# A fused FFN, linear attention and FFN kernel: W2's load, the statistics' stores, TensorE's fillers and row 1's routing in the first phase

## What was changed

W2's four loads follow the two stores of x directly on the sync engine's queue, and the two stores of row 0's statistics are issued by ScalarE, after its first six copies. TensorE gets 24 fillers instead of 10 before the first turn of phase 0, and 3 more between each of the first three turns and its up. Row 1's powers on GpSimd move from visits 1 and 2 to 3 and 4, and so do the gathers that go without the rest before them. HOT0 is 5 instead of 4, so that row 1's routing, its tiles on GpSimd and its first gathers (FIRST0) come a visit later.

```diff
-        HOT0, HOT1 = 4, 8
+        HOT0, HOT1 = 5, 8
         FIRST0, FIRST1 = HOT0 + 4, HOT1 + 4
...
+        def store_stats(eng, b, h):
+            lo, hi = h * T // 2, (h + 1) * T // 2
+            need(eng, ln0["rstd"], 2 * b + h)
+            eng.dma_start(rows0_v[b][:, lo:hi, D:RW], MR0[b][:, lo:hi, :]).then_inc(s_rows0[b], 16)
...
# sync engine
             store_x(0, 0)
             store_x(0, 1)
-            store_stats(0, 0)
-            store_stats(0, 1)
             for e in range(NE):
                 load_w2(e)
...
                 if ph == 0 and v in (7, 8):
-                    store_stats(1, v - 7)
+                    store_stats(eng, 1, v - 7)
...
# GpSimd
-                if v in (1, 2):
-                    pow_front(1, v - 1)
+                if v in (3, 4):
+                    pow_front(1, v - 3)
                 if v + EARLY0 < T:
-                    gather(0, 0, v + EARLY0, second=v in (1, 2))
+                    gather(0, 0, v + EARLY0, second=v in (3, 4))
...
# TensorE
             eng.wait_ge(s_foldd, 6)
-            busy(10)
-            turn_in(0, 0)
-            up(0)
-            turn_in(0, 1)
-            up(1)
-            turn_in(0, 2)
-            up(2)
+            busy(24)
+            for t in range(UP_LEAD):
+                turn_in(0, t)
+                busy(3)
+                up(t)
             turn_in(0, 3)
             eng.wait_ge(s_w["w2"], 16 * NE)
...
# ScalarE
             front_copy(NG)
             front_copy(NG + 1)
+            store_stats(eng, 0, 0)
+            store_stats(eng, 0, 1)
             hots(0, NG - 1)
             place_lanes(0)
             front_copy(NG + 2)
```

## What the kernel has to compute

```python
def ffn(x):                                     # x: (2, 2048, 128)
    idx = argmax(softmax(x @ Wg + bg))          # one of 4 experts
    h = gelu(einsum('bld,edf->belf', x, W1) + b1)   # 128 -> 512
    y = einsum('belf,efd->beld', h, W2) + b2        # 512 -> 128
    return sum(y * onehot(idx))
def attn(x):
    q, k, v = x @ Wq.T, x @ Wk.T, x @ Wv.T
    q, k = elu(q @ proj) + 1, elu(k @ proj) + 1     # 32 features
    return (q @ (k.T @ v)) / (sum(q) + 1e-8)
x = x + 0.5 * ffn(layernorm(x))
x = x + attn(layernorm(x))
x = x + 0.5 * ffn(layernorm(x))
```

## The kernel as it stood

| | |
|---|---|
| median of 3 runs | 239.19 us (236.12 to 240.87) |
| profiled execution, its own time | 237.03 us |
| its span | 235.3 us |
| TensorE busy | 205.2 us (87%) |
| VectorE busy | 159.9 us (68%) |
| ScalarE busy | 127.5 us (54%) |
| GpSimd busy | 160.9 us (68%) |
| mean granted TensorE clock | 0.953 |

### Its profile

How to read it: one execution, slowest core, us unless ns; L and a number is a source line. 1 busy time by engine, 2 the same in 40 slices (tenths; PEclk the granted TensorE clock), 3 DMA queues, 4 the chain that set the end, 5 groups by cost and what they waited for, 6 DMA issues and landing times. The chain is left out here.

```text
span 235.3 us, 6286 instructions
## 1 busy us (share of the span) xinstructions
PE 205.2 (87%) x1740; PEld 193.0 (82%) x1740; DVE 159.9 (68%) x641; ACT 127.5 (54%) x406; POOL 160.9 (68%) x226
## 2 busy tenths in 40 slices
PE   8889489987999989999988989999879899999900
PEld 7879369986999888989978987889769899999900
DVE  3799362489988979698888869698585655543400
ACT  1515044657655677545674586744474667676500
POOL 7222886874768587064137788859877888888875
PEclk9999956999999999999999999999997999999975
DMA  4996659972644452235702953425741797662111
GB/s 96 380 317 153 206 200 340 299 179 84 235 156 170 171 200 69 98 133 202 276 1 95 349 165 97 153 94 177 281 151 47 265 333 232 236 226 75 45 56 45
DMA packets 28454, 41.69 MB, mean 177 GB/s; under 512 B 7795, under 2 KB 14851, under 8 KB 28422
## 3 DMA queue, kind: packets, MB, share of 16 engines
q1 hardware_dynamic: 24448, 34.24, 41.1%
q0 software_dynamic: 3072, 6.82, 11.3%
q10 hardware_dynamic: 902, 0.23, 0.4%
HBM read 9.41 MB, written 6.82 MB: 69 GB/s over the span
## 5 line engine op out<-in xcount | busy, mean ns | idle before, releaser
L1141 ACT ACTIVATE hT<-U,slab 128x128 f32<-128x128 f32 x304 | 87.0, 371 | 54.5 <-PE U L966 53.8
L966 PE MATMUL U<-hT_in,slab 128*128 (+1 forms) x608 | 85.8, 286 | 1.6 <-ACT hT_in L1135 1.5
L977 PE MATMUL DN<-W,hT 128*128 (+1 forms) x608 | 83.5, 282 | 0.0
L966 PEld LDWEIGHTS U<-hT_in,slab 128*128 128x128 f32 x608 | 77.6, 200 | 2.8 <-issue 2.2
L977 PEld LDWEIGHTS DN<-W,hT 128*128 128x128 f32 x608 | 75.5, 196 | 1.2 <-issue 0.8
L430 POOL DMA_INDIRECT G<-rows,src x64 | 62.7, 980 | 15.8 <-issue 10.2
L731 DVE SCALAR_TENSOR_TENSOR G<-DN,mask,G 128x128 f32 (+1 forms) x76 | 26.5, 348 | 30.9 <-PE DN L977 29.5
L416 POOL MEMSET rest<- 128x512 f32 (+1 forms) x79 | 35.8, 453 | 8.9 <-DVE G L731 3.4
L442 POOL DMA_INDIRECT out_dram<-G x32 | 31.8, 992 | 7.2 <-issue 6.4
L707 DVE TENSOR_SCALAR xn<-G 128x128 f32<-128x128 f32 x64 | 24.8, 396 | 6.8 <-DMA G<-rows,src 6.6
L1135 ACT ACTIVATE hT_in<-TR 128x128 f32<-128x128 f32 (+1 forms) x44 | 14.5, 329 | 21.8 <-PE TR L957 20.0
(11 more groups left out here) (159 smaller groups left out, 219.4 us busy)
## 6 DMA issues: line engine op xcount, KB each, us to landing
slab<-W SPq DMA_DIRECT2D x76, 322.0 KB
rows<-G SPq DMA_DIRECT2D x8, 288.0 KB, 2.1
rows<-X SPq DMA_DIRECT2D x4, 512.0 KB, 9.7
X<-in_L_attn_x_dram SPq DMA_DIRECT2D x4, 256.0 KB, 6.3
X<-in_L_attn_x_dram SPq DMA_DIRECT2D x2, 512.0 KB, 8.4
W<-in_L_ffn_W_dram SPq DMA_DIRECT2D x1, 1024.0 KB, 11.2
W<-in_L_ffn_W_dram SPq DMA_DIRECT2D x4, 256.0 KB, 4.4
G<-rows,src POOLq DMA_INDIRECT x64, 3.0
```

The costliest lines, as they stand in the source:

```text
L966: i = eng.matmul(U[s % 3][:, c * P:(c + 1) * P], slab[s % NSLAB][:, c * P:(c + 1) * P], hT_in[ph % 2][:, bass.ds(v * P - expert_at[s], P)] ...
L977: i = eng.matmul(DN[s % 2][:, 0:D], hT[s % NHT][:, c * P:(c + 1) * P], W2[:, bass.ds(expert_at[s] + c * NE * D, D)], start=(c == 0 and not ...
L1141: i = eng.activation(hT[s % NHT][:, c * P:(c + 1) * P], U[s % 3][:, c * P:(c + 1) * P], ACT.Gelu, bias=slab[s % NSLAB][:, F + c:F + c + 1])
```

## A guess before measuring

The prediction took the kernel to be filling its pipeline where the change acts, and the later phases to be bound by TensorE. It summed 239.2 - 4 - 0.5 + 0.8 = 235.5 us and predicted 235.4, range 232.3 to 238.4.

## Measured

Slower: a run takes 1.4% more time than it did.

The changed kernel takes 240.76 us (median of 10 runs, 239.04 to 245.04) against 238.21 us before (10 runs, 235.41 to 240.87). The ratio is 1.0138, with a 95% interval of 1.0091 to 1.0186: it is slower by 1.4%, where 1.6% faster was forecast. A ratio leaves out the runs that lie over 1.5% above the fastest of their kernel, which the medians in us do not. The profiled execution took 240.93 us, with a span of 239.2 us; before it was 235.3 us.

A forecast was written before the change was run, and what follows sets the result against it.

The forecast's parts named there:

- Fillers keep TensorE at full clock, and visit 4's up starts 4 us sooner: Start of phase 0: 24 fillers and three per copy keep TensorE busy; visit 4's up near 36.8 us instead of 40.86.
- The gathers, issued every 1.69 us, still arrive in time: First tiles of phase 0: gathers issued every 1.69 us were claimed to arrive in time for the earlier ups.
- the term of 4 us: Start of phase 0: rounds of 1.7 us against 2.87 before were to take 4 us off the kernel.
- The later powers and routing gain 0.5 us: Phase 0, tiles 9 and 10: most of VectorE's gather waits (1.24 and 0.65 us) go; counted as 0.5 us gained.
- ScalarE's stores cost 0.8 us: ScalarE before its one-hots at 18.03 us: issuing two stores (2.6 and 1.7 us) exceeds 2.1 us free; 0.8 us lost.
- The way to a slower kernel that the prediction named: Start: stores land late, gather 0 moves from 23 to 27 us, clock falls; about 242 us, no chance of its own.
- The later phases keep the difference: Later phases: bound by TensorE, they were assumed to keep the summed gain, giving 235.5 us from 239.2.

## Afterwards

### Why the prediction was wrong

**The main cause.** The change is slower because HOT0 went from 4 to 5. Row 1's one-hots, a part of its routing (2.27 us on VectorE), moved from visit 6 to visit 7 of phase 0, and there stand directly ahead of tile 13's normalization, which TensorE needs for its next turn. TensorE stood idle for 3.71 us, and behind that the granted clock was 0.50 (1.2 GHz); the stretch from down 8 to down 10 (the downs of phase 0 are counted from 0) took 10.3 us instead of 5.2. With HOT0 alone put back to 4 the kernel took 237.08 us (ratio to the kernel before 0.9930) instead of 240.76 (1.0138). With HOT0 left at 5 and only tile 13's normalization put ahead of the one-hots it took 238.25 us (1.0031). With only the later powers and HOT0 given to the kernel before, it took 240.62 us (1.0126). So the order on VectorE accounts for about half of the 2.1 points between the changed kernel and the one with HOT0 put back (1.0138 less 0.9930), each difference with an uncertainty of about 0.6 points. A gap of 1.79 us that is left with the order turned round, and the loss between downs 15 and 16, below, are the other things that the traces show of HOT0; neither was tried by itself.

**Fillers keep TensorE at full clock, and visit 4's up starts 4 us sooner: right at that place.** The first down was forecast near 33.7 us and started at 34.02. Visit 4's up was forecast near 36.8 and started at 36.95, where it had been 40.86. The clock was 1.00 where it had been 0.50. The Trainium skill's page "TensorE: Matmul & The Clock Gate", section "Part 1: The HAM clock gate", says that the throttled state is the default and that activity releases it. The trace agrees: 0.50 at 30 us with the fillers ending at 25.3 and a gap of 3.0 us behind them, and 1.00 with fillers that end at 28.6.

**"The gathers, issued every 1.69 us, still arrive in time": this step failed.** It carried the largest term of the sum, a gain of 4 us. With TensorE nearly 4 us ahead, tiles 6 and 7 were the next limit. Tile 7's gather was issued at 36.00 us and its tile was normalized at 40.35; TensorE waited 2.28 us and then ran at 0.50. The lead of 3.9 us at visit 2 was -0.3 us at visit 4. The gathers start no earlier than before, so what TensorE gains ahead of them it waits out. With powers and HOT0 back and only the fillers, W2 and the stores changed, the kernel took 237.71 us (1.0027): the term of 4 us, with the 0.8 us taken off for the stores, came to about nothing. How much is lost at this place differs: the wait for tiles 6 and 7 was 2.28 us in the changed kernel and 1.56, 1.13 and 0.42 us in three others with the same fillers, stores and first gathers, and only behind the 2.28 us was the clock 0.50. When the first eight gathers of the kernel with only fillers, W2 and stores changed were issued with a shorter rest between them, it kept 3.88 us of lead at visits 3 and 4 and took 236.08 us (0.9888). So the pace of the gathers is what had taken the lead at that place. Whether the whole gain in time comes from there is open: the shorter rest was not tried without the new fillers, and in the profiled execution a later gather took the lead away again by down 7.

**The later powers and routing gain 0.5 us: this step failed, in sign, by the routing.** With only these two moved the kernel took 240.62 us (1.0126), a loss of about 3 us. The prediction looked at the wait that they remove (1.24 us for a gather) and said that the same work lands on VectorE a visit later, without asking ahead of which tile. That cost 5.0 us between downs 8 and 10, less the 2.6 us gained between downs 6 and 8 by not routing there. A further 1.3 us went between downs 15 and 16. In the trace, row 1's visit tables and masks (68.0 to 70.1 us) now follow a scaling of the attention's keys, one visit later than before. In the profiles, the kernels with HOT0 at 5 lose 1.3 to 1.7 us there, and those with HOT0 at 4 at most 0.3. That it is the tables which do it was not tried by itself. The powers are another matter. With fillers, W2 and stores changed and HOT0 at 4, VectorE waited 1.03 and 1.52 us for the gathers of tiles 9 and 10 with the powers at their old visits, and 0.15 us and nothing with the later powers, as the prediction said. The ratios are 1.0027 and 0.9930. These two kernels ran on different chips and never side by side, and their medians are 0.6 us apart (237.71 and 237.08), so that the size of this gain is open.

**ScalarE's stores cost 0.8 us: the mechanism was wrong, and the cost is not shown.** Forecast was a delay of ScalarE by their issue, which took 0.4 and 0.6 us; ScalarE still stood idle for 2.14 us behind them, so it delayed nothing. What moved was the first gather: it waited until 23.82 us for the statistics to land, against 22.97 before. That this is near 0.8 us is chance: the first tile was normalized at 26.73 us, sooner than before (27.51), and the delay could be felt only at tile 7, whose gather was issued 0.96 us later. That wait differs from kernel to kernel with the same code there: in three of six profiled kernels the gather waited for the store, to between 23.6 and 24.0 us, and in the others it was released by its indices, at 22.9, 23.0 and 25.0. Whether the store's queue or W2 beside it delays the landing stays open. Putting only the old fillers back into the changed kernel gave 244.5 us (1.0230), against 1.0126 for the kernel with the old W2 order, stores and fillers and the same visits. The intervals overlap, so a cost of this part is possible and not shown. The way to a slower kernel that the prediction named, a first gather at 27 us and a clock that falls at the start all the same, did not come about: the time was lost later.

**The later phases keep the difference: right for phase 1.** It stayed at 3.5 us from visit 16 of phase 0 to the end of phase 1. In the profiled pair it then varied between 2.4 and 4.0 us. Two small slips of the forecast are of no weight: its terms add up to 235.5 us where it says 235.4, and the ten fillers ran from 22.86 to 25.3 us where it says 22.77 to 25.2.

### What to carry to other kernels

A block of work that is moved by one step is to be judged by what it stands ahead of at its new place, not by its length. Here 2.3 us of one-hots cost TensorE waits of 1.6 us in all in front of a tile that is turned two visits later, and a gap of 3.7 us and a low clock in front of one that is turned in the next visit. And where one engine is sped up, the next arrival has to be checked tile by tile with its landing time, not with the interval of its issues: a lead of 3.9 us lasted until the first tile whose gather was still on its way.

### What the runs showed of the hardware that was not expected

- A gather's landing is not fixed. The median from issue to landing is 3.0 us; tile 7's in the changed kernel took 4.35 us while the DMA share stood near 1.0 (36 to 44 us), and tile 10's in the kernel with the shorter rests 6.5 us (41.40 to 47.88), with the share at 0.9 to 1.1.
- A gap costs twice where the clock falls behind it: once as idle time, once in ups of 1.92 us in place of 1.06. But its length alone did not say whether it falls. Gaps of 2.28 and 3.71 us in the changed kernel were followed by 0.50. One of 1.79 us (tile 13 normalized ahead of the one-hots) and two of 1.5 us (only fillers, W2 and stores changed) left 1.00. But one of 1.45 us (only HOT0 put back) and one of 1.56 us ahead of the first turn (only powers and HOT0 changed) were followed by 0.50.
- The clock can also fall ahead of all that: with the old fillers in the changed kernel it was 0.50 from 16 to 22 us in the profiled execution, where the kernel before and the changed one have 1.00.
